# Multiplying a zeroed tile on TensorE at three places of an audio tower's first item

**Profiler page.** One profiled execution on the slowest core, in us unless ns is written; L12 is line 12 of the kernel. 1 busy time (PEld: TensorE's weight loads), 2 busy tenths in 40 slices (PEclk: granted clock), 3 DMA queues, 4 the chain that ended last, 5 costly groups with the idle time before them and its releaser, 6 DMA issues.

```text
span 1080.3 us, 24483 instructions
## 1 busy us (share of the span) xinstructions
PE 974.1 (90%) x8540; PEld 780.0 (72%) x8540; DVE 762.1 (71%) x1697; ACT 715.9 (66%) x1201; POOL 85.1 (8%) x94
## 2 busy tenths in 40 slices
PE   4679899999999999999999999999999999987654
PEld 3457687777787787877787787877787877766422
DVE  5244767868686878868686878778686878766652
ACT  1043486777859586867869585867769595857570
POOL 3000100000101010000001010000001010100000
PEclk9699999999999999999999999999999999999975
DMA  3630402122212103022222113021222122020200
GB/s 85 178 56 8 62 4 47 35 30 48 31 36 41 31 19 58 21 30 48 30 44 34 29 33 45 19 40 39 30 48 31 34 39 35 11 32 10 31 11 10
DMA packets 45929, 40.67 MB, mean 38 GB/s; under 512 B 6674, under 2 KB 45644, under 8 KB 45900
## 3 DMA queue, kind: packets, MB, share of 16 engines
q1 hardware_dynamic: 45900, 40.30, 21.1%
HBM read 10.28 MB, written 4.11 MB: 13 GB/s over the span
## 4 chain that ended last, share of the span: by engine, by line
PE 75%; DVE 12%; issue 5%; ACT 4%; DMA 2%; SPq 1%; DVEq 0%; ACTq 0%
PE bank L763 11%; PE bank L968 10%; PE bank L772 10%; PE bank L800 9%; PE pair L889 4%; PE bank L781 4%; PE pair L930 3%; PE bank L978 3%; DVE g_ext L1153 3%; PE bank L986 3%; PE bank L945 3%; PE pair L877 2%; PE bank L919 2%; PE pair L910 2%; DMA xs<-in_x 2%
## 5 line engine op out<-in xcount | busy, mean ns | idle before, releaser
L1165 DVE SCALAR_TENSOR_TENSOR gpr<-gpr,bank 128x1004 f32<-128x1004 f32 x128 | 151.5, 1195 | 57.4 <-ACT gpr L714 46.2
L1153 DVE TENSOR_REDUCE g_ext<-pair 128x4 f32<-128x1004 f32 x128 | 149.5, 1190 | 5.5 <-PE pair L889 5.5
L717 ACT ACTIVATE gpr<-gpr 128x1004 f32<-128x1004 f32 x128 | 133.2, 1042 | 17.7 <-DVE gpr L1165 17.7
L711 ACT ACTIVATE gpr<-pair 128x1004 f32<-128x1004 f32 x128 | 128.8, 1006 | 20.7 <-PE pair L930 19.1
L714 ACT ACTIVATE gpr<-gpr 128x1004 f32<-128x1004 f32 x128 | 130.3, 1030 | 1.0
L968 PE MATMUL bank<-f_yt,w 128*128 128x251 f32 x512 | 123.1, 384 | 1.3 <-ACT f_yt L637 1.1
L695 ACT ACTIVATE fpr<-pair 128x748 f32<-128x748 f32 x128 | 99.1, 792 | 10.8 <-PE pair L913 10.2
L968 PEld LDWEIGHTS bank<-f_yt,w 128*128 128x128 f32 x512 | 93.3, 192 | 11.3 <-ACT f_yt L637 1.7
L889 PE MATMUL pair<-g_K,g_Q 128*128 128x251 f16 x512 | 71.8, 273 | 19.6 <-DVE g_ext L1153 16.3
L930 PE MATMUL pair<-g_Q,g_K 128*128 128x251 f16 x512 | 77.2, 274 | 6.4 <-ACT gpr L711 3.8
L733 ACT ACTIVATE h<-bank,col 128x251 fp8e4<-128x251 f32 x128 | 53.1, 467 | 34.2 <-PE bank L968 33.3
(11 more groups left out here) (210 smaller groups left out, 2113.3 us busy)
## 6 DMA issues: line engine op xcount, KB each, us to landing
f_Q<-f_qh SPq DMA_DIRECT2D x32, 128.0 KB, 3.4
f_K<-f_kh SPq DMA_DIRECT2D x32, 128.0 KB, 3.8
g_Q<-g_qh SPq DMA_DIRECT2D x32, 128.0 KB, 3.5
g_K<-g_kh SPq DMA_DIRECT2D x32, 128.0 KB, 4.8
xs<-in_x SPq DMA_DIRECT2D x16, 128.0 KB
f_Q<-f_ql SPq DMA_DIRECT2D x16, 128.0 KB, 4.3
f_K<-f_kl SPq DMA_DIRECT2D x16, 128.0 KB, 4.5
g_Q<-g_ql SPq DMA_DIRECT2D x16, 128.0 KB, 5.4
```

The source lines that it names most:

```text
L711: ac.activation(slots, sco.bank(stage)[:, :, 0:2 * T], ACT.Ln).then_inc(g_log.sem, 1)
L717: ac.activation(slots, slots, ACT.Exp, scale=-1.0).then_inc(sg.pr.sem, 1)
L1153: ve.tensor_reduce(g.ext[:, :, 2 * n2:2 * n2 + 2].rearrange("p k j -> p j k"), sco.bank(stage)[:, :, 0:2 * T].rearrange("p h (k t) -> p h ...
L1165: ve.scalar_tensor_tensor(t, t, CLOSEST, shift[:, None, 0:2 * T].to_broadcast([P, 2, 2 * T]), ALU.max, ALU.subtract).then_inc(g_shift.sem, 1)
```

**Timings so far.**

- time, median of 3 (lowest to highest): 1085.19 us (1083.42 to 1085.30)
- profiled execution: time, span: 1082.43 us, 1080.3 us
- TensorE (PE) / VectorE (DVE) / ScalarE (ACT) busy: 90% / 71% / 66% of the span
- mean granted clock of TensorE: 0.966
- first product of the first item starts (its input has landed): 10.53 us
- granted clock from 20 to 25, 25 to 30, 30 to 35 us: 0.81, 0.51, 0.83
- granted clock from 35 to 40, 40 to 45, 45 to 50, 50 to 55 us: 0.50, 0.64, 0.70, 0.62
- granted clock from 120 to 160 us: 1.00

**Task.**

```python
h = _L0_tok_ref(x, ...)                   # 32-tap causal filter over time, then two 256x256 projections
h = h + _L0_attn_ref(_layernorm(h), ...)  # layer f: 16 heads, causal, every fourth key left out
h = h + _L0_ffn_ref(_layernorm(h), ...)   # 256 -> 1024 -> 256, the hidden layer rounded to 8 bits
h = h + _L1_attn_ref(_layernorm(h), ...)  # layer g: 16 heads, softmax of minus the distance of query and key
h = h + _L1_ffn_ref(_layernorm(h), ...)   # 8 experts of one weight, 100 tokens each
return h
```

**Change tried.** VectorE sets a tile of 128 x 512 bf16 values to zero as its first instruction. TensorE multiplies a part of this tile by the tile, 512 columns at a time, into a bank of PSUM that holds nothing at that time (the first use of the bank is in the next turn): 22 times before it waits for the first loads, 15 times after tok_h of the first item, and 26 times after f_k of the first item. No result of these products is read, and nothing waits for them but TensorE's own order.

```diff
+BUSY = (22, 15, 26)
...
+        spare = sb("spare", [P, 512], BF16)
...
-        zeroed = sem("zeroed")
+        zeroed, spare_set = sem("zeroed"), sem("spare_set")
...
         @block.tensor
         def _(pe):
+            def keep_busy(n):
+
+                for _ in range(n):
+                    pe.matmul(banks[3][:, :], spare[:, 0:P], spare[:, :], start=True, stop=True)
+
+            pe.wait_ge(spare_set, 1)
+            keep_busy(BUSY[0])
             pe.wait_ge(loaded_taps, 16 * N_TAPS)
...
                     pe.wait_ge(s_sT.sem, s_sT.at(b))
                     bank_free(gen, turn, stage, it)
                     project(stage, st_, wc)
+                    if first(b):
+                        keep_busy(BUSY[1])
...
                     bank_free(gen, turn, stage, it)
+                    if stage == "f_k" and first(b):
+                        busy_after = BUSY[2]
+                    else:
+                        busy_after = 0
                     project_tokens(stage, (wf if layer is f else wg)[stage[2]], layer.yt)
+                    keep_busy(busy_after)
...
         @block.vector
         def _(ve):
+            ve.memset(spare[:], 0.0).then_inc(spare_set, 1)
             for t in [f.Q, f.K, g.Q, g.K]:
                 ve.memset(t[:], 0.0).then_inc(zeroed, 1)
```

**After the run.** About level: a run takes 0.42% less time than it did.

| | before | with the change |
|---|---|---|
| time, median of 11 executions (lowest to highest) | 1083.88 us (1080.79 to 1085.30) | 1078.93 us (1075.69 to 1083.99) |
| ratio to before, 95% interval | | 0.9958 (0.9941 to 0.9975) |
| profiled execution: time, span | 1082.43 us, 1080.3 us | 1075.69 us, 1073.6 us |
| mean granted clock of TensorE | 0.966 | 0.973 |

The kernel is faster by 0.42%, about 4.6 us. The profiled execution with the change is the fastest of the 11, so its span, 6.7 us shorter, shows more than the usual gain.

What follows compares the result with a forecast made beforehand. The first item's serial stages, with nothing overlapping and TensorE largely at its lower clock, were taken to cost kernel time directly. Gains of 2.4, 0.5 and 2.7 us made 5.6 us; predicted 1079.2 us, between 1075.8 and 1082.0 us.

Steps and rivals of the forecast that it cites:

- The sum of the forecast: First item's serial stages: 2.4 us before the transposes, 0.5 us transposes, 2.7 us query and key products, 5.6 us in all.
- the strongest way to a slower kernel: Zeros don't raise the clock; fillers take 0.44 us each, overrun the gaps by some 6 us: 1091 us; slower has 0.04.
- The layer norm's gap: First item, 3.97 us idle: 15 fillers hold the clock; transposes give 0.5 us, query and key products 2.7 us.
- The first group: 22 fillers before the input: convolution gives about 1.1 us, filter product about 1.7 us; 2.4 us after the zeroing delay.
- The second item's input: Comes 10.30 us after its issue and sets the next step, so little of the scores' over 1 us is counted.
- a part that the forecast had named as possible and not counted: After the wait for the second item's input: up to 2.7 us more if the clock outlasts that wait.
- VectorE's delay: At the kernel's start: zeroing the tile delays VectorE by some 0.4 us.

**Why the prediction was right in its mechanism and missed in two of its terms.**

The main cause of the 4.6 us is the one forecast: with products of zeros (the fillers) in its waits, TensorE runs at the higher of its two clocks in the first item's serial stages. The query and key products, 6.11 us before, took 3.64 us, the granted clock of 25 to 30 us rose from 0.51 to 1.00, and the key's copy behind them started 5.00 us earlier. The second item stood 5.48 us earlier at its sum with the bias, the fifth and the sixteenth 5.79 us. With the same 63 products at the same places but 16 instead of 512 columns wide, the kernel was at 0.9985 of the time before (0.9970 to 1.0001): by the estimates about two thirds of the gain hang on the fillers' work, and the interval allows anything from all of it to less than a third.

The forecast time, 1079.2 us, met the measured 1078.93 us within 0.3 us, and that closeness is luck. The sum of the forecast was 5.6 us, and its time lay 6.0 us below the 1085.19 us that three executions of the kernel before had given; the gain measured was 4.6 us, from 1083.88 us.

**Does multiplying zeros raise the clock?** The forecast named a failure of this as the strongest way to a slower kernel, 1091 us. It does: the 26 fillers behind the keys took 5.78 us, 0.22 us each, as estimated, the first 22 with a slow start 7.32 us, and the next products behind each group ran at the high clock (the granted clock fell to 0.69 only from 35 to 40 us, in the first scores). The Trainium skill says in "TensorE: Matmul & The Clock Gate", Part 1, that the throttled clock is the default and activity releases it; the trace agrees, with 0.51 granted behind an idle stretch of 3.97 us and 1.00 where 15 fillers filled it.

**The layer norm's gap: right.** The transposes were to give 0.5 us and gave 0.41 (1.07 to 0.66 us); queries and keys were to give 2.7 us and gave 2.47. In every kernel with these 15 fillers queries and keys took 3.7 us up to the key's copy, in every kernel without wide fillers there 5.3 to 6.1 us.

**The first group: mis-sized.** The forecast gave 2.4 us to the input's convolution and the filter product. In the profiled execution the projection behind them started 2.11 us earlier, 0.19 us of it since the input had landed earlier, but this execution is one that went well. The step that failed is that 22 fillers hold the clock up to the filter product: in the profiles of four other kernels with the same 22 fillers that product took 3.4 to 3.8 us, as before, since TensorE waits 1.8 to 2.0 us for the input and then 0.6 to 1.3 us for a transfer of biases that the forecast had left out. With 30 fillers and 4 more behind the first product the waits were filled, it took 1.99 us, and the time was 0.9954 of before (0.9938 to 0.9969). This may also be why the profiled execution gained 6.7 us of span and the median only 4.6 us; no other execution of the change was profiled.

**The second item's input: right, and partly given back.** The forecast had the second item's input set the next step whatever the scores do. It does: the scores' end and the row maxima came before it, and TensorE waited 1.30 us for it. Of the 5.00 us at the key's copy 4.33 us were left there, as the input's transfer took 10.96 us instead of 10.30 us. The second item's value product then gave 1.14 us back (3.42 to 2.28 us), a part that the forecast had named as possible and not counted. That is chance at least in part: with the same 26 fillers and the first waits filled it took 3.54 us, against 2.49 us with the change and 3.63 us before in the same view.

**VectorE's delay: over-estimated.** Zeroing the tile took 0.27 us and moved the next instruction by 0.28 us (1.32 to 1.60 us), not 0.4 us. The first item's first product started no later than before, at 10.34 instead of 10.53 us.

**What the sum did not have in it.** The forecast had no term for what added instructions do far from the place where they stand. Six kernels with one or two of the three groups, 15 to 48 fillers, took 2.4 to 4.0 us longer than the kernel before between the start of the second layer and the fifth item, in one profile each; the change and three others with 63 to 75 fillers, some of them narrow, lost nothing there (130.3 to 130.4 us). The number of TensorE's instructions shifts the transfers of code, and in those six one ran beside the second item's 8 KB transfer of row maxima, which landed after 3.3 to 3.5 instead of 1.8 us; in five the clock also fell to 0.72 from 132 to 138 us. With the third group made 16 columns wide instead of taken out, the stretch was back at 130.27 us from 134.28 us. In the times the loss is plain where only the third group was left, 1.0041 (1.0028 to 1.0054), or only the first was taken out, 1.0013 (0.9996 to 1.0031) with queries and keys as fast as with the change. Where only the third was taken out it isn't: 0.9981 (0.9959 to 1.0003), against 0.9973 (0.9956 to 0.9989) with that group narrow. So the change as it is was spared, by the number of its instructions, a loss of a few microseconds for which no term of the forecast stood.

**What stays open.** Whether the code transfer is what holds the 8 KB transfer for 1.5 us, and how: the two met in all six kernels with the loss and in none of the other five, but no run moved the code transfer alone. Whether the clock's fall at 132 us follows from the longer waits ahead of it. What the third group is worth in itself, which the intervals put between nothing and some 4 us. And how much of each total arises in the last turns, where the profiles differ by up to 3.1 us.

**What to carry to other kernels.**

Where stages follow one another on TensorE with waits between them, filling a wait with products that nobody reads pays what the next stage saves at the high clock, if the filler ends before the wait does; a second short wait behind it can lose the clock again, as it did here in four of five profiles with 22 fillers. To find what one part of such a change is worth, make its instructions narrow rather than taking them out: the number of instructions has effects of its own, here 2.4 to 4.0 us of one stretch in single profiles. Read where a gain of the first microseconds still stands at the loop's first items, before the time of the whole kernel is explained by it.

**What the runs showed of the hardware that was not expected.**

- Code transfers move with the number of instructions: one starts 3.5 us behind the start of the second layer with no fillers, 1.4 to 1.7 us behind it with 15 to 48, and 6.4 to 7.0 us ahead of it with 63 to 75. Where it met a small transfer on the path, that one took longer (3.3 to 3.5 instead of 1.8 us for 8 KB). The Trainium skill, "Runtime: NRT & Kernel Launch", section "Instruction fetch mechanics", has instruction memory refilled in blocks of 16 KiB by a DMA queue of the sequencer, its cost mostly hidden. The trace agrees on the size (0.02 MB each); on the cost, TensorE's waits at two such meetings were longer by 0.7 to 0.9 us and by 0.9 us in the six kernels, if the meeting is their cause.
- The same 22 fillers from the same start at 1.28 us took 6.22, 6.44, 6.52, 7.21 and 7.32 us in five profiles: the moment at which the clock rises differs between executions. The Trainium skill, "TensorE: Matmul & The Clock Gate", Part 1, calls the number of slow products at the start variable from run to run, and the five times agree.
